# Squares around a row's first element, powers in three parts, semaphore clears on four engines, two leading chunks in a graph attention kernel

### What does this kernel compute?

```python
# x 10000 x 768, 5000 edges sorted by dst; LN = layer norm over the 768 columns
def gat_layer(x, W, a_src, a_dst, bias, src, dst, heads, out_c):
    h = (x @ W).reshape(n, heads, out_c)
    al_s, al_d = einsum('nhc,hc->nh', h, a_src), einsum('nhc,hc->nh', h, a_dst)
    e = leaky_relu(al_s[src] + al_d[dst], 0.2)
    alpha = segment_softmax(e, dst)                  # over the edges of one dst
    return segment_sum(h[src] * alpha[:, :, None], dst) + bias
x = x + gat_layer(elu(gat_layer(LN(x), W1, ..., heads=8)), W2, ..., heads=1)
x = x + moe_ffn(LN(x))                               # 8 experts, top 2
```

### What was edited?

The sum of squares is now taken around the row's first element instead of its mean, right behind the tile's eviction, into a scratch tile; a tenth column of the logits' weights carries the first element along, and VectorE corrects the variance by the distance of mean and first element. Variances and powers come in three parts (24, 8 and 8 columns), between which GpSimd issues the gathers for layer 1. Four engines clear the semaphores. In layer 1, GpSimd takes the second deviation of group 0 before its logit gathers, and TensorE does the first two chunks of group 0 ahead of the rest.

```diff
@@ Kit.clear
-                for sem in self.made:
+                for sem in self.made[0::4]:
                     pool.sem_clear(sem)
+            @block.vector
+            def _(dve):
+                for sem in self.made[1::4]:
+                    dve.sem_clear(sem)
...
@@ prepare_edges
-        HALF_T = (0, BN, ET)
+        PARTS = (0, 24, BN, ET)
...
             def square(q):
-                act.wait_ge(s_mean, q // TG + 1)
-                act.wait_ge(s_turned, 2 * (KC + q) + 2)
-                act.activation(ring(q), ring(q), ACT.Square, bias=nmean[:, q:q + 1], accum_out=dev[:, q:q + 1]).then_inc(s_sq, 1)
+                wait(act, s_sq, q)
+                act.activation(sjunk[:], ring(q), ACT.Square, bias=ring(q)[:, 0:1], scale=-1.0,
+                               accum_out=dev[:, q:q + 1]).then_inc(s_sq, 1)
             def tiles(lo, hi):
                 for q in range(lo, hi):
...
-                    if LAG <= q < BN + LAG:
-                        square(q - LAG)
+                    evict(KC + q)
+                    if q < BN:
+                        square(q)
...
@@ GpSimd, behind the 40 gathers
-            pool.wait_ge(s_gidx, 1)
-            for G in range(2):
...
-            for n in range(2):
-                pool.wait_ge(s_dev, n + 1)
-                cols = slice(HALF_T[1 - n], HALF_T[2 - n])
-                pool.tensor_tensor(dev[:, cols], dev[:, cols], half[:, cols], ALU.pow).then_inc(s_rstd, 1)
+            power(0)
+            pool.wait_ge(s_gidx, 1)
+            rows_in(0)
+            power(1)
+            power(2)
+            rows_in(1)
...
@@ VectorE, behind the sort
             dve.tensor_copy(s["pnode"][:, 0:(NG - 1) * TG], p_count[:, 0:(NG - 1) * TG])
+            deviations(0)
             means(7)
...
+            deviations(1)
             for q in range(BN + 4, ET):
                 tile_moments(q)
-            deviations(1)
-            deviations(0)
+            deviations(2)
             means(8)
+            target_logits(0)
+            target_logits(1)
             means(9)
-            target_logits(1)
-            target_logits(0)
+            target_logits(2)
@@ gat_layer_1, GpSimd
             deviations(0, 0)
+            deviations(0, 1)
             pool.wait_ge(s["ald_stored"], 32)
             logits_in(0, 0)
-            deviations(0, 1)
@@ gat_layer_1, TensorE
             def body(g, w, nxt, chain):
+                first = isinstance(g, int) and g == 0
+                if first:
+                    for m in range(2):
+                        products(0, 0, m, 0)
+                        products(0, 0, m, 1)
                 for m in range(6):
-                    products(g, w, m, 0)
+                    if not (first and m < 2):
+                        products(g, w, m, 0)
...
```

More of the change, by code:

```diff
@@ L94, in _ @@
             def _(pool):
-                for sem in self.made:
+                for sem in self.made[0::4]:
                     pool.sem_clear(sem)
+            @block.vector
+            def _(dve):
+                for sem in self.made[1::4]:
+                    dve.sem_clear(sem)
+            @block.scalar
+            def _(act):
+                for sem in self.made[2::4]:
+                    act.sem_clear(sem)
+            @block.sync
+            def _(sp):
+                for sem in self.made[3::4]:
+                    sp.sem_clear(sem)
     def sems(self, name, n):
@@ L134 @@
 EARLY, LOOPED, LATE = 12, 10, 9
-LAG = 9
 BN = 32
@@ L166, in prepare_edges @@
         v_f = k.sb("v_f", [P, KC, 2 * HEADS])
-        vcat = k.sb("vcat", [P, KC, HEADS + 1])
+        vcat = k.sb("vcat", [P, KC, HEADS + 2])
+        sjunk = k.sb("sjunk", [P, D], BF16)
         v_sum = k.sb("v_sum", [P, HEADS])
-        col_r = k.sb("col_r", [ET, 2, P], I32)
-        col_rf = k.sb("col_rf", [ET, 2, P])
+        logits_or_cols = k.sb("logits_or_cols", [P, 4 * P])
+        col_r = logits_or_cols[0:ET, 0:2 * P].bitcast(I32).rearrange("t (n p) -> t n p", n=2)
+        col_rf = logits_or_cols[0:ET, 2 * P:4 * P].rearrange("t (n p) -> t n p", n=2)
         dst_f = k.sb("dst_f", [P, ET])
@@ L204, in prepare_edges @@
         edge_f = k.sb("edge_f", [1, 2])
-        lraw = k.sb("lraw", [P, ET, HEADS + 1])
+        lraw = logits_or_cols[:, 0:ET * (HEADS + 2)].rearrange("p (t h) -> p t h", h=HEADS + 2)
+        away = k.sb("away", [P, ET])
         nmean = k.sb("nmean", [P, ET])
@@ L219, in prepare_edges @@
          s_run, s_table, s_got, s_read, s_last, s_tri, s_own, s_turned, s_out, s_prod, s_colt, s_cols, s_amat, s_vcat,
-         s_vsum, s_vsum_out, s_rows, s_lraw, s_mean, s_sq, s_dev, s_rstd, s_ald, s_inh, s_lrow, s_back, s_a2, s_gidx,
+         s_vsum, s_vsum_out, s_rows, s_lraw, s_sq, s_dev, s_rstd, s_ald, s_inh, s_lrow, s_back, s_a2, s_gidx,
          s_bn, s_mv) = [
@@ L225, in prepare_edges @@
                                       "last", "tri", "own", "turned", "out", "prod", "colt", "cols", "amat", "vcat",
-                                      "vsum", "vsum_out", "rows", "lraw", "mean", "sq", "dev", "rstd", "ald", "inh", "lrow", "back", "a2", "gidx", "bn", "mv")]
+                                      "vsum", "vsum_out", "rows", "lraw", "sq", "dev", "rstd", "ald", "inh", "lrow", "back", "a2", "gidx", "bn", "mv")]
         s_w1 = k.sems("s_w1_", KC)
@@ L286, in _ @@
             sp.dma_start(d["masks"][0, :].rearrange("(t j) -> t j", j=P), mask[:]).then_inc(s_maskst, 16)
-            for n in (1, 0):
-                lo, hi = HALF_T[n], HALF_T[n + 1]
-                sp.wait_ge(s_ald, 2 - n)
+            for n, (lo, hi) in enumerate(((0, BN), (BN, ET))):
+                sp.wait_ge(s_ald, n + 2)
                 sp.dma_start(d["ald"][lo * P:hi * P, :].rearrange("(t p) h -> p t h", p=P), ald[:, lo:hi, :]).then_inc(s["ald_stored"], 16)
@@ L316, in _ @@
             pool.memset(vcat[:, :, HEADS:HEADS + 1], 1.0)
+            pool.memset(vcat[:, :, HEADS + 1:HEADS + 2], 0.0).then_inc(s_inh, 1)
+            pool.wait_ge(s_inh, 4)
+            pool.tensor_copy(vcat[:, 0, HEADS + 1:HEADS + 2], s["ident"][:, 0:1])
             pool.memset(before[:], 1.0)
@@ L337, in _, with power, rows_in @@
                                         bass.IndirectOffsetOnAxis(ap=row_i[:, q:q + 1], axis=0)).then_inc(raw_in[q % RING], 16)
-            pool.wait_ge(s_gidx, 1)
-            for G in range(2):
+            def power(n):
+                pool.wait_ge(s_dev, n + 1)
+                cols = slice(PARTS[n], PARTS[n + 1])
+                pool.tensor_tensor(dev[:, cols], dev[:, cols], half[:, cols], ALU.pow).then_inc(s_rstd, 1)
+            def rows_in(G):
                 for j in range(TG):
@@ L366, in means @@
                 dve.tensor_copy(lraw[:, TG * G:TG * G + TG, :],
[L367 to L372, removed]
+                                p_v[:, LCOL:LCOL + TG * (HEADS + 2)].rearrange("p (t h) -> p t h", h=HEADS + 2)).then_inc(s_lraw, 1)
             def w2_vectors(m):
@@ L387, in deviations @@
             def deviations(n):
-                lo, hi = HALF_T[n], HALF_T[n + 1]
-                if n == 0:
+                lo, hi = PARTS[n], PARTS[n + 1]
+                if hi <= BN:
                     dve.wait_ge(s_sq, hi)
-                    dve.tensor_scalar(dev[:, lo:hi], dev[:, lo:hi], 1.0 / D, EPS, ALU.mult, ALU.add).then_inc(s_dev, 1)
+                    dve.wait_ge(s_lraw, hi // TG)
+                    step(dve.tensor_scalar(nmean[:, lo:hi], lraw[:, lo:hi, HEADS], -1.0 / D, None, ALU.mult))
+                    step(dve.tensor_tensor(away[:, lo:hi], nmean[:, lo:hi], lraw[:, lo:hi, HEADS + 1], ALU.add))
+                    step(dve.tensor_tensor(away[:, lo:hi], away[:, lo:hi], away[:, lo:hi], ALU.mult))
+                    step(dve.scalar_tensor_tensor(dev[:, lo:hi], dev[:, lo:hi], 1.0 / D, away[:, lo:hi], ALU.mult, ALU.subtract))
+                    dve.tensor_scalar(dev[:, lo:hi], dev[:, lo:hi], 0.0, EPS, ALU.max, ALU.add).then_inc(s_dev, 1)
                 else:
-                    dve.tensor_scalar(nmean[:, lo:hi], mv[:, :, 0], -1.0, None, ALU.mult).then_inc(s_mean, 1)
+                    step(dve.tensor_scalar(nmean[:, lo:hi], mv[:, :, 0], -1.0, None, ALU.mult))
                     dve.tensor_scalar(dev[:, lo:hi], mv[:, :, 1], EPS, None, ALU.add).then_inc(s_dev, 1)
             def target_logits(n):
-                lo, hi = HALF_T[n], HALF_T[n + 1]
+                lo, hi = PARTS[n], PARTS[n + 1]
                 size = [P, hi - lo, HEADS]
-                dve.wait_ge(s_mean, BN // TG + n)
+                dve.wait_ge(s_lraw, hi // TG)
                 step(dve.tensor_tensor(shift[:, lo:hi, :], nmean[:, lo:hi].unsqueeze(2).broadcast_to(size),
@@ L402, in target_logits @@
                 step(dve.tensor_tensor(shift[:, lo:hi, :], shift[:, lo:hi, :], lraw[:, lo:hi, 0:HEADS], ALU.add))
-                dve.wait_ge(s_rstd, 2 - n)
+                dve.wait_ge(s_rstd, n + 1)
```

(12 more changed lines are left out.)

### What did one profiled run look like?

How to read it: one execution, slowest core, us unless ns; L and a number is a source line. 1 busy time by engine, 2 the same in 40 slices (tenths; PEclk the granted TensorE clock), 3 DMA queues, 4 the chain that set the end, 5 groups by cost and what they waited for, 6 DMA issues and landing times. The chain is left out here.

```text
span 1792.6 us, 25949 instructions
## 1 busy us (share of the span) xinstructions
PE 1594.0 (89%) x8452; PEld 1296.9 (72%) x8452; DVE 1083.9 (60%) x2311; ACT 651.6 (36%) x1116; POOL 700.3 (39%) x807
## 2 busy tenths in 40 slices
PE   8778367999999993799899975999999999999999
PEld 4333246777777783588889974888888888888887
DVE  5573258777777662565575625656656655666663
ACT  4455234544444431233223203323433432342341
POOL 5133368655566203143223004344344334334430
PEclk9889588999999996799999996999999999999999
DMA  9424102322222513123223123453354344335331
GB/s 265 95 82 124 46 11 66 105 72 71 72 71 72 89 42 98 56 80 103 101 79 105 72 88 109 130 182 111 114 166 141 113 142 167 105 124 179 118 106 71
DMA packets 100146, 185.59 MB, mean 104 GB/s; under 512 B 28112, under 2 KB 59138, under 8 KB 99956
## 3 DMA queue, kind: packets, MB, share of 16 engines
q1 hardware_dynamic: 78964, 105.87, 18.1%
q0 software_dynamic: 21120, 78.93, 15.6%
HBM read 121.54 MB, written 63.21 MB: 103 GB/s over the span
## 5 line engine op out<-in xcount | busy, mean ns | idle before, releaser
L1972 PE MATMUL f_p_row<-w1s,f_hs 128*128 128x384 f32 x1440 | 289.0, 340 | 0.0
L1134 PE MATMUL a_p_h<-a_xt,w1s 128*128 128x512 f32 x1080 | 281.2, 411 | 0.0
L1531 PE MATMUL b_p_row<-w2s,b_xt 128*128 128x384 f32 x1440 | 274.5, 347 | 0.0
L1956 PE MATMUL f_p_h<-f_xt,w1s 128*128 128x512 f32 x1080 | 266.6, 398 | 0.0
L1531 PEld LDWEIGHTS b_p_row<-w2s,b_xt 128*128 128x128 f32 x1440 | 258.3, 195 | 6.5 <-issue 6.1
L1972 PEld LDWEIGHTS f_p_row<-w1s,f_hs 128*128 128x128 f32 x1440 | 254.1, 188 | 0.4 <-DVE f_hs L1863 0.3
L1134 PEld LDWEIGHTS a_p_h<-a_xt,w1s 128*128 128x128 f32 x1080 | 204.9, 196 | 43.2 <-issue 2.2
L1956 PEld LDWEIGHTS f_p_h<-f_xt,w1s 128*128 128x128 f32 x1080 | 200.6, 189 | 45.9 <-issue 0.3
L1682 POOL DMA_INDIRECT wraw<-layer,f_stage x80 | 86.3, 1079 | 224.7 <-PE f_p_t L1920 222.1
L1807 DVE TENSOR_TENSOR f_xt<-f_p_t,f_xt 128x384 fp32r<-128x384 f32 x160 | 88.5, 553 | 114.6 <-ACT f_xt L1720 114.3
L1694 POOL TENSOR_TENSOR f_x<-f_x,wraw 128x768 f32<-128x768 f32 x76 | 138.9, 1839 | 23.2 <-DMA f_x<-in_x_dram 22.9
(11 more groups left out here) (304 smaller groups left out, 2616.6 us busy)
## 6 DMA issues: line engine op xcount, KB each, us to landing
f_x<-in_x_dram SPq DMA_DIRECT2D x80, 384.0 KB, 5.4
out_dram<-f_res SPq DMA_DIRECT2D x80, 384.0 KB, 5.8
layer<-b_rows SPq DMA_DIRECT2D x40, 384.0 KB, 2.4
layer<-a_rows SPq DMA_DIRECT2D x50, 256.0 KB, 3.2
layer<-a_rows SPq DMA_DIRECT2D x10, 260.0 KB, 3.1
o_key<-in_dst_dram SPq DMA_DIRECT2D x1, 2500.0 KB, 15.4
o_both<-in_L_gnn_W_dram SPq DMA_DIRECT2D x6, 384.0 KB, 5.6
wraw<-in_L_gnn_W_dram SPq DMA_DIRECT2D x8, 288.0 KB, 28.2
```

The lines of the kernel that those rows point to most:

```text
L1134: mm = pe.matmul(out, lhs(x), rhs(y), start=start and i == 0, stop=stop and i == 2, skip_group_check=True)
L1531: mm = pe.matmul(ROW[u % 4][:, 0:HALF], xt[:, w, x, kk, t * P:(t + 1) * P], w2s[:, y, kk, h * HALF:(h + 1) * HALF], start=kk == 0 and i == ...
L1956: mm = pe.matmul(H[(w + m) % 2][:], s["f1"][:, x, kk, m * P:(m + 1) * P], xt[:, w, y, kk, :], start=kk == 0 and i == 0, stop=kk == KC - 1 ...
L1972: mm = pe.matmul(ROW[u % 3][:, 0:HALF], hs[:, x, m, t * P:(t + 1) * P], s["f2"][:, y, m, cols], start=False, stop=m == FC - 1 and i == 2, ...
```

### What were the times without the change?

| | us |
|---|---|
| median of 3 runs | 1795.15 |
| profiled execution | 1794.35 |
| its span in the trace | 1792.6 |
| TensorE busy | 1594.0 (89%) |
| VectorE busy | 1083.9 (60%) |
| ScalarE busy | 651.6 (36%) |
| GpSimd busy | 700.3 (39%) |

### What was expected?

The prediction took TensorE to bound the sort stage, a tile about every 2.6 us. Terms 9 + 1 + 12 + 4 + 1 = 27, rounded to 28 for the loop, gave 1767 us, 8 in 10 between 1759 and 1778.

### Did it help?

The kernel now needs 1.3% less time.

| | before | after |
|---|---|---|
| median, us | 1794.74 (4 runs) | 1772.3 (4 runs, 1769.1 to 1775.76) |
| ratio | | 0.9867, 95% interval 0.9843 to 0.989 |
| profiled execution, us | 1794.35 | 1770.45 |
| its span, us | 1792.6 | 1768.7 |
| GpSimd busy, us | 700.3 | 709.3 |

What follows compares the result with a forecast made beforehand.

Steps and rivals of the forecast that it cites:

- Nine tiles ahead of the sort matmuls: Sort stage before its matmuls: with squares right behind the eviction, nine tiles take 22.6 us, not 31.8; about 9 us back.
- End of the stage: After the sort matmuls: one more wait of 1 us goes, and VectorE ends 1 us behind the last PSUM copy, 12 saved.
- Powers of the first 32 columns move ahead: End of the sort stage: these powers no longer follow GpSimd's gathers, so VectorE ends 1 us behind its copy; 12 us saved.
- Clear: Semaphore clear behind the sort stage: with its barriers most of GpSimd's 8.50 us; quartered, it saves about 4 us.
- quartered, about 4 us go: Semaphore clear behind the sort stage: a quarter of the clear on GpSimd saves about 4 of its 8.50 us.
- Start of layer 1: Start of layer 1: taking the second deviation earlier gives 1 us.
- Two leading chunks: Layer 1, group 0: they give nothing, as VectorE waits 19.44 us for gathers behind sixteen position gathers on GpSimd.
- Ranking loop: Ranking loop: removed gather wait set against squares crowding the early weight split, nothing credited; yet the sum 27 rounded to 28.

### Why was the prediction right in direction and size, and where it was not?

The main cause of the gain is the timing of the squares. A tile's gather may start only when the square of the tile twelve back has freed the buffer, and squares nine tiles late left three tiles of lead. With the squares alone put back late, the kernel took 1791.1 us, against 1772.3 changed and 1794.7 before: 18.8 of 22.4 us. The total came near the forecast partly by luck, as terms missed in both directions: the stretches below give 9.3 for 9, 14.3 for 13, 0 for 4, 4.6 for 1, and a loss of 2.6 for a gain of 1.

- **Nine tiles ahead of the sort matmuls, 9 us forecast.** Right: 31.8 us became 22.55, and with late squares again 31.76, with stops of 3.67 and 2.06 us.
- **End of the stage, 1 + 12 us forecast.** The size was right, by luck: the stretch from the sort matmuls to the stage's last instruction fell by 14.3 us (47.8 to 33.5). The reason failed: "Powers of the first 32 columns move ahead" does not save the 12 us. VectorE does end 1 us behind its last copy from PSUM, as forecast, but that is not what shortens the stage. With all powers behind all gathers, layer 1 began 34.85 us after the sort matmuls, earlier than the changed kernel's 41.42; with late squares and powers still in three parts the stretch to the stage's end took 47.2, nearly the 47.8 of before. The old powers were late because the gathers ahead of them, and the variances too, waited for squares that ended at 176.7 us, as VectorE's timeline of the kernel before shows (L391 takes the variances, L674 is the square):

```profile
176.72 0.18 DVE L391 TENSOR_SCALAR o_dev<-o_dev 128x32 f32<-128x32 f32 x1 [7.78 <-ACT raw L674]
```

- **Clear, 4 us forecast.** The step "quartered, about 4 us go" held for the clear, by 2.9 to 4.3 us, and missed in the net: the gap between stage and layer 1 stayed at 8 us. In the changed kernel with GpSimd alone clearing, 7.2 us passed after the last gather had landed; with four engines, 4.3. That gain of 2.9 us stands in the traces; the medians (1775.9 and 1772.3 us) agree, though their intervals overlap. But the change also put four gathers last, and 3.64 us pass while they land. With no gather in flight at the end the gap was 7.97 us before, on one engine, and 3.69 us with all powers behind all gathers, on four: 4.3 us less, between kernels that differ in more than the clear. That the end of the stage waits for their landing is inferred from the DMA share, which falls to 0 ahead of the 4.3 us.
- **Start of layer 1, 1 us forecast.** It gave 4.6: the logits began 1.2 us earlier (17.0 us after the start, then 15.85), close to the forecast, and took 1.1 us less (6.89, then 5.79). The other 2.3 us arose at the sixteen position gathers; no run isolates them.
- **Two leading chunks, 0 forecast.** Right: without them the kernel took 1771.5 us, and the product behind the wait for gathers came 73.7 us after layer 1's start, not 73.2.
- **Ranking loop, 1 us gained forecast (by rounding up; the removed gather wait was set against squares in the W1 copies).** This step failed: the loop ended 2.6 us later. It began 3.2 us later; 2.0 of these passed between the first W1 copy and the loop, where the squares stand, and 1.2 ahead of it. In the loop the gather wait of 3.42 us went, but the forecast left out what the freed gathers do to others: they kept the DMA engines busy up to 72 us, W2's load needed 35.3 us instead of 28.2, and VectorE waited 2.87 us for it. The loop took 57.0 us, before 57.6. In four more kernels with early squares the wait was 4.6, 6.1, 6.9 and 10.2 us, with loops of 60.8, 64.2, 66.2 and 67.5 us; three of these have the head and the loop of the changed kernel unchanged, so its own trace shows the mildest case. With squares put back late there was no wait. But the load is not all: there the loop still took 60.2 us, at a granted clock of 0.80 where it was 0.85 before, and in the loop of 66.2 us the clock was 0.74, not 0.82. With W2 first used six steps later, to remove the wait, the loop's spacing changed too and the loop took 69.5 us, so the share of the load in the loop's length stays open. Moving the three squares behind the W1 copies started the loop 3.5 us earlier and gained nothing (1774.1 us), as the wait was 10.2.

On the load, the Trainium skill, page "DMA: Bandwidth & Descriptors", section "Queues, rings and completion order", says that each DMA engine takes turns between the queue rows that have work, a packet at a time. The traces agree in outcome: W2's load is on SyncE's queue and the gathers are on GpSimd's, yet with the gathers released earlier the load took 7 us longer.

By the two traces: 9.3 + 14.3 + 4.6, less 2.6 in head and loop, is 25.6 us; 1.7 of them were lost behind 280 us, and the timed medians differ by 22.4.

### What carries over to other kernels?

When a prefetch depends on a buffer, look for the last reader of the buffer, not for the first: here a statistic that could be taken around any nearby value, not the mean, freed three quarters of a ring. Then ask what else uses the DMA engines while the freed transfers run, and when each load in flight has its first use. At the end of a stage put the transfers first and the arithmetic last, so that their landing is hidden: that order made the stretch from the sort matmuls to layer 1 6.6 us shorter here. An unchanged gap can hide two changes of opposite sign, and one trace of a loop can be its luckiest: with the same code this one took 57.0 to 66.2 us.

### What did the hardware show?

The gap behind the sort stage went by what GpSimd did last: it was 7.96 us with gathers last, 3.69 us with powers last, both with clears on four engines. The load of W2, 288 KB a transfer, needed 28.2 and 27.7 us from issue to landing (medians of a run) in the two kernels with late squares, and 35.3 to 40.2 us in the six with early ones, whose gathers start earlier.
